# Attention scores in three passes of split queries and keys, in place of fp32 matmuls

## The diff under test

ScalarE's copy of queries and keys now writes the high half, in fp32r, into `ring_hi`. VectorE subtracts it from the PSUM bank and writes the low half into `ring_lo`, at the end of its slot. Both buffers are those of the expert layers' hidden values, so the first write waits for the last matmul of the expert layer. The scores of each block of columns are made in three passes, with both heads in each pass. `qk_done`, for which TensorE waits, now comes from VectorE, and `qk_hi_done` from ScalarE.

```diff
--- before.py
+++ after.py
@@ -181,12 +181,12 @@
             return m[:, at:at + 2 * PC].rearrange("p (h c) -> p h c", c=PC)
 
         xg_flat = xg_mem[:].rearrange("p k q c -> p (k q c)")
-        qk_sb = [xg_flat[:, k * HALF:(k + 1) * HALF] for k in range(2)]
-        s_sb = [by_head(xg_flat, 2 * HALF + k * 2 * PC) for k in range(2)]
+        qk_hl = [[m[:, 0, k * HALF:(k + 1) * HALF] for m in (ring_hi, ring_lo)] for k in range(2)]
+        s_sb = [by_head(xg_flat, k * 2 * PC) for k in range(2)]
         p_sb = [by_head(big, k * 2 * PC) for k in range(2)]
         pt_sb = [by_head(m, 0) for m in (y_mem, yout_mem[:].rearrange("p k q d -> p (k q d)"))]
         ctx_sb = [big[:, 4 * PC + k * SEQ:4 * PC + (k + 1) * SEQ] for k in range(2)]
-        assert 4 * PC + 2 * SEQ == 2 * WIDE and 2 * PC <= 2 * BLOCK and 2 * HALF + 4 * PC <= XR * BQ * REC
+        assert 4 * PC + 2 * SEQ == 2 * WIDE and 2 * PC <= 2 * BLOCK and 4 * PC <= XR * BQ * REC
 
 
         pair = [ctx.enter_context(nc.psum_tensor(f"pair{k}", [P, 2 * HALF], F32)) for k in range(4)]
@@ -236,7 +236,7 @@
         lat_mm, lat_hi_done, lat_lo_done = sem("lat_mm"), sem("lat_hi_done"), sem("lat_lo_done")
 
         v_mm, v_done = sem("v_mm"), [sem("v0_done"), sem("v1_done")]
-        qk_mm, qk_done, s_mm, max_done, exp_done = (sem("qk_mm"), sem("qk_done"), sem("s_mm"), sem("max_done"), sem("exp_done"))
+        qk_mm, qk_hi_done, qk_done, s_mm, max_done, exp_done = (sem("qk_mm"), sem("qk_hi_done"), sem("qk_done"), sem("s_mm"), sem("max_done"), sem("exp_done"))
         rec_done, pn_done, t_mm = sem("rec_done"), sem("pn_done"), sem("t_mm")
 
         pt_done = [sem("pt_act"), sem("pt_dve")]
@@ -627,9 +627,11 @@
                     if n > 0:
                         pe.wait_ge(max_done, 2 * n)
                     for q0, keys, dst in ((P, SEQ, slice(P, PC)), (0, P, slice(0, P))):
-                        for j in range(2):
-                            m = qk_sb[k][j * HD:(j + 1) * HD, :]
-                            last = T.matmul(s_bank[j][:, dst], m[:, q0:q0 + P], m[:, SEQ:SEQ + keys], start=True, stop=True)
+                        for a, b in ((0, 1), (1, 0), (0, 0)):
+                            for j in range(2):
+                                q, key = (qk_hl[k][m][j * HD:(j + 1) * HD, :] for m in (a, b))
+                                last = T.matmul(s_bank[j][:, dst], q[:, q0:q0 + P], key[:, SEQ:SEQ + keys],
+                                                start=q0 > 0 and b == 1, stop=a == b, skip_group_check=True)
                     last.then_inc(s_mm, 1)
                 if live(i):
                     n, k, b, h = i, i % 2, i // PAIRS, i % PAIRS
@@ -870,10 +872,10 @@
                     act.wait_ge(qk_mm, n + 1)
 
                     if n == 0:
-                        act.wait_ge(cw_done, BLOCKS)
+                        act.wait_ge(l2_lo_done, STEPS)
                     if n >= 2:
                         act.wait_ge(s_mm, n - 1)
-                    A(qk_sb[k], qk_bank, ACT.Copy).then_inc(qk_done, 1)
+                    A(qk_hl[k][0], qk_bank, ACT.Copy).then_inc(qk_hi_done, 1)
 
             for dst, src in ((cent[:], centroids), (bp_col[:], bp), (wp_t_sb[:], wp_t), (router_w[:, 0:D], wp)):
                 act.dma_start(dst, src).then_inc(small_loaded, 16)
@@ -1303,6 +1305,11 @@
                         for m in range(2):
                             dve.wait_ge(y_stored[m], 16 * BQ * len(range(m, BLOCKS, 2)))
                     V.tensor_copy(pt_sb[k][:, 1, :], t_bank[1][:, 0:PC]).then_inc(pt_done[1], 1)
+                if live(i + 4):
+                    n, k = i + 4, i % 2
+                    dve.wait_ge(qk_hi_done, n + 1)
+                    hi, lo = qk_hl[k]
+                    V.tensor_tensor(lo, qk_bank, hi.bitcast(F32), ALU.subtract).then_inc(qk_done, 1)
                 if i > 0 and i % PAIRS == 0:
                     b = i // PAIRS - 1
                     dve.wait_ge(o_mm, i)
```

## The program it belongs to

```python
latent_kv = x @ w_kv_down
kv = latent_kv @ w_kv_up
k, v = (kv[..., :HD], kv[..., HD:])
k = k.reshape(Bx, Tx, N_HEAD, HEAD_SIZE)
v = v.reshape(Bx, Tx, N_HEAD, HEAD_SIZE)
q = (x @ w_q).reshape(Bx, Tx, N_HEAD, HEAD_SIZE)
scale = HEAD_SIZE ** (-0.5)
att = jnp.einsum('bqhd,bkhd->bhqk', q, k) * scale
causal = jnp.tril(jnp.ones((Tx, Tx), dtype=bool))
att = jnp.where(causal, att, -jnp.inf)
att = jax.nn.softmax(att, axis=-1)
y = jnp.einsum('bhqk,bkhd->bqhd', att, v)
y = y.reshape(Bx, Tx, HD)
return y @ w_out
```

## The kernel as it stood

| | before |
|---|---|
| time, median of 3 runs | 1163.33 us (1161.24 to 1164.51) |
| the profiled execution's own time | 1163.07 us |
| its span | 1161.3 us |
| PE busy | 906.1 us (78%) |
| DVE busy | 816.6 us (70%) |
| ACT busy | 680.2 us (59%) |
| POOL busy | 537.6 us (46%) |
| share of PE in the chain that ended last | 67% |
| share of DVE in that chain | 18% |
| PE, 640 to 720 us (attention) | 78.98 us busy of 80, granted clock 1.00 |
| DVE, 640 to 720 us | 53.02 us busy of 80 |
| ACT, 640 to 720 us | 56.33 us busy of 80 |

### Profiler output for the unedited kernel

The page is one execution under the profiler, slowest core; times in us unless marked ns, Lnnn a source line. Parts: engine busy times, 40 slices in busy tenths (PEclk is TensorE's granted clock), DMA queues, the critical chain, the costliest instruction groups (busy, mean ns, idle before and its releaser), DMA issues.

```text
span 1161.3 us, 21164 instructions
## 1 busy us (share of the span) xinstructions
PE 906.1 (78%) x6217; PEld 735.9 (63%) x6217; DVE 816.6 (70%) x3204; ACT 680.2 (59%) x1928; POOL 537.6 (46%) x606
## 2 busy tenths in 40 slices
PE   3340099999799999999999999999953302999991
PEld 3340077777678878887888788888743201777771
DVE  6888468888576666666666666666558881788883
ACT  6220077777567677776776777777742201777771
POOL 1366626655644444434444444344404564466554
PEclk9665589999999999999999999999976655999996
DMA  9816547787270000000000000000000116577774
GB/s 329 315 45 214 206 145 230 245 274 236 80 252 1 2 1 2 1 1 2 2 1 2 2 2 1 2 1 3 1 1 31 45 42 224 174 241 247 258 228 137
DMA packets 58545, 122.67 MB, mean 106 GB/s; under 512 B 8248, under 2 KB 33216, under 8 KB 51520
## 3 DMA queue, kind: packets, MB, share of 16 engines
q1 hardware_dynamic: 47712, 100.38, 25.8%
q0 software_dynamic: 9984, 20.73, 5.2%
q10 hardware_dynamic: 736, 0.22, 0.1%
HBM read 77.67 MB, written 43.63 MB: 104 GB/s over the span
## 4 chain that ended last, share of the span: by engine, by line
PE 67%; DVE 18%; issue 6%; POOL 3%; ACT 2%; DMA 2%; SPq 0%; POOLq 0%; DVEq 0%; ACTq 0%
PE pair L632 9%; PE pair L647 9%; PE pair L681 7%; PE pair L658 7%; PE pair L568 4%; PE pair L570 4%; PE pair L569 4%; PE pair L537 3%; PE pair L539 3%; PE pair L538 3%; PE pair L548 3%; PE pair L549 3%; PE pair L556 3%; PE pair L564 2%; PE pair L525 2%
## 5 line engine op out<-in xcount | busy, mean ns | idle before, releaser
L457 POOL TENSOR_TENSOR big<-big,row_rec 128x256 f32<-128x256 f32 (+1 forms) x256 | 206.1, 826 | 305.5 <-DVE row_rec L1295 305.5
L855 ACT ACTIVATE big<-xg_mem,neg_max 128x128 f32<-128x128 f32 (+1 forms) x512 | 226.8, 444 | 147.2 <-DVE neg_max L1278 147.2
L431 POOL DMA_INDIRECT pair_out<-yout_mem,row_i x184 | 188.2, 1023 | 159.5 <-DVE yout_mem L1180 116.5
L423 POOL DMA_INDIRECT lists<-rec,pos_i x128 | 127.8, 998 | 141.2 <-DVE pos_i L1053 104.6
L792 ACT ACTIVATE big<-pair,bias_at 128x512 f32<-128x512 f32 x184 | 126.7, 689 | 74.3 <-PE pair L539 70.3
L1161 DVE TENSOR_TENSOR ring_lo<-big,ring_hi 128x512 fp32r<-128x512 f32 x184 | 127.4, 693 | 54.6 <-ACT ring_hi L797 44.8
L1278 DVE CUSTOM_DVE_ANT_0 xg_mem<-pair,later 128x128 f32<-128x128 f32 (+1 forms) x512 | 151.8, 352 | 15.3 <-PE pair L632 15.1
L632 PE MATMUL pair<-xg_mem 64*128 64x256 f32 (+1 forms) x1024 | 118.8, 351 | 0.5 <-DVE neg_max L1278 0.5
L1295 DVE RECIPROCAL row_rec<-row_sum 128x4 f32<-128x4 f32 x128 | 22.7, 177 | 137.1 <-ACT big L855 137.1
L632 PEld LDWEIGHTS pair<-xg_mem 64*128 64x128 f32 x1024 | 88.5, 186 | 39.4 <-issue 31.4
L681 PE MATMUL pair<-ident,big 128*128 128x128 f32 x768 | 104.6, 272 | 2.4 <-POOL big L457 2.4
(11 more groups left out here) (241 smaller groups left out, 2240.5 us busy)
## 6 DMA issues: line engine op xcount, KB each, us to landing
wring_mem<-wrec SPq DMA_DIRECT2D x46, 1024.0 KB, 6.4
lists<-empty SPq DMA_DIRECT2D x46, 264.0 KB, 4.9
xg_mem<-lists SPq DMA_DIRECT2D x46, 264.0 KB, 2.8
stage_mem<-pair_out SPq DMA_DIRECT2D x16, 512.0 KB, 6.8
wrec<-wring_mem SPq DMA_DIRECT2D x4, 1024.0 KB, 10.9
wrec<-att_w SPq DMA_DIRECT2D x4, 1024.0 KB, 12.2
pair_out<-yout_mem,row_i POOLq DMA_INDIRECT x184
x_tok<-in_x SPq DMA_DIRECT2D x4, 512.0 KB, 11.0
```

Source lines behind the costliest of these rows:

```text
L423: G.indirect_dma_start(lists[f][:, :], bass.IndirectOffsetOnAxis(ap=pos_i[n % 2][:, k, i:i + 1], axis=0), rec[:, g * WT + i, :], None).the ...
L431: G.indirect_dma_start(pair_out[:, :], to, yout[n % 2][:, q, :], None).then_inc(y_stored[n % 2], 16)
L457: last = G.tensor_tensor(p_sb[k][:, :, cols], p_sb[k][:, :, cols], r, ALU.mult)
L855: last = A(p_sb[k][:, j, cols], s_sb[k][:, j, cols], ACT.Exp, bias=neg_max[:, k, j, t:t + 1], scale=-1.0, accum_out=row_sum[:, k, j, t:t + 1])
```

## Forecast, written ahead of the run

The loop through VectorE and ScalarE was taken to bound the attention: 4.2 us plus 0.6 us of other VectorE work, 4.8 against 4.32 us a slot. About 0.5 us in some 128 slots: 1163.3 + 65 = 1228 us, range 1205 to 1245.

## Timing with the edit

New time over old: 1.0438, so slower.

The changed kernel takes 1213.52 us (median of 4 runs, 1212.60 to 1214.68), the kernel before on the same chips 1162.44 us: a ratio of 1.0438, 95% interval 1.0418 to 1.0458. It is slower by 51 us.

A forecast was written before the change was run, and what follows sets the result against it.

The forecast's parts named there:

- The way and the cause: In attention, VectorE's low half behind ScalarE's high half makes each slot about 0.5 us longer; chance of slower 0.90.
- a ring: In attention, VectorE's maxima, ScalarE's exponentials, VectorE again: a second limit close behind TensorE, 3.19 us before the change.
- The bare ring: One attention slot's loop through VectorE and ScalarE without VectorE's other work: 3.19 us before, 4.2 us after.
- VectorE's other work in the ring: In attention, value copies, low halves of 256 and norm with residual add: 4.7 us in eight slots, 0.6 us each.
- The slot before: An attention slot of the unchanged kernel, counted as 88 in 380 us: 4.32 us each.
- The number: Whole kernel: 1163.3 + 65 = 1228 us, from some 128 attention slots each about 0.5 us longer.
- The slot after the change: An attention slot of the changed kernel, the loop's 4.2 us with 0.6 us of VectorE's other work: 4.8 us.
- TensorE's gain: In the attention's score matmuls, three fp32r passes free 0.4 to 0.5 us of 0.93 us a slot, which becomes waiting.
- about 3.9 us that TensorE would need: TensorE's own time for an attention slot with three passes, against 4.32 us for the slot before the change.
- the way to 1115 us: In attention, low half lands in VectorE's waiting, TensorE keeps 0.4 us a slot: near 1115 us; chance of faster 0.07.

## Looking back

### Why the prediction was right, and where it wasn't

**The way and the cause: right.** The prediction said that a ring stood close behind TensorE: VectorE's row maxima, ScalarE's exponentials and copies, and VectorE again. The low half at its end would make it the limit. The main cause of the measured 51 us is that VectorE's subtraction stands behind ScalarE's copy at the end of the slot, ahead of the next slot's maxima. With the subtraction alone, and the old fp32 matmuls on TensorE, the kernel took 1213.2 us, as long as with the whole change (1213.5). With the three passes alone it took 1163.2 us, the kernel before being at 1162.5. With all of the work, but the subtraction moved into VectorE's wait for the exponentials (and TensorE's projections to their slot's end), it took 1170.6 us, where TensorE's move by itself gave 1217.0. So it is the place in the order that costs nearly all of the time; at the other place the same work left 8 us, whose cause is open.

**The bare ring: nearly right.** For a slot in which VectorE has no other work, 4.2 us were forecast: 3.46 us until ScalarE's high half ends, 0.1 us of hand-over and 0.65 us of subtraction. 4.09 us came, as 3.45, 0.03 and 0.61 us.

**VectorE's other work in the ring: too large.** The prediction put 4.7 us into eight slots, 0.6 us each, for two value copies, two low halves and one norm with the residual add. Eight slots after the change, from a first maximum at 640.55 us to that at 677.03, took 36.48 us; less 8 x 4.09 leaves 3.76 us, 0.47 each. Two things make it less than the durations before the change. The norm's two instructions took 0.74 us together instead of 1.40 (more on this in the last section). And back to back each instruction holds the engine up for less than its duration, a value copy of 0.68 us for 0.60 us.

**The slot before: too long.** The prediction counted 88 slots in 380 us and had 4.32 us. The stretch, 480 to 860 us, ran past the last maximum at 838.8 us, so 20 us of other work were spread over the slots; from the first maximum to the last a slot was 4.14 us.

**The number, in part by luck.** The slot after the change was forecast at 4.8 us and came at 4.54, the slot before was taken as 4.32 us and was 4.14. The two errors go the same way and largely cancel in the difference: 0.48 us, rounded to 0.5, against the measured 0.40. That is why 1228 us is only 14 us too high. With the true slot before and the same ring the sum would have been 4.8 less 4.14, 0.66 us a slot, and near 1247 us in all, above the stated range of 1205 to 1245.

**TensorE's gain: wrong.** The prediction said that three fp32r passes would free 0.4 to 0.5 us of the 0.93 us that the score matmuls were busy, and gave no row for it. They freed 0.01 us: from the scores' start to the next group's 0.84 us instead of 0.85, and with the passes alone the kernel took 1163.2 us against 1162.5. The total didn't suffer, as the ring hid TensorE in either case. But the step "about 3.9 us that TensorE would need" should have read 4.14, and the way to 1115 us that the prediction left open wasn't there: even with the ring out of the way, the passes had nothing to give. The Trainium skill, FP8 and Floating Point Precision, TensorE Precision Notes, says that true fp32 takes four passes through the array. Three instead of four made 0.01 us of difference here; the measurement decides.

### What to carry to other kernels

Where one engine is busy in every slice, look for the second limit before adding work to an engine that seems free: take one slot of that engine, follow it through every engine it waits for until it comes back to its own next slot, and see whether the new work stands inside that loop or in one of its waits. Here VectorE was busy two thirds of the time, and 0.69 us added to it cost 0.40 us a slot at the loop's end, 51 us in all, while with it in the wait for the exponentials the kernel was 8 us longer in all. And measure the prize alone first: with the low half left out, the kernel took 1163.2 us against 1162.5, so the passes had nothing to give.

### What the runs showed that I had not expected

**Three passes of fp32r with 64 rows cost what fp32 did.** 0.84 and 0.85 us for both heads' scores. In the kernel with the passes alone a pass with both heads' 256 columns starts 0.11 to 0.12 us ahead of the next, as one 128-row matmul of 256 columns does in the projections, so the two heads run side by side in the array. The Trainium skill, TensorEngine Tiling (Array Packing), The Solution, says that the array can work as independent tiles; the trace agrees. By the starts of the single matmuls, the three passes with 256 columns took 0.46 us where fp32 took 0.54, and the three with 128 columns 0.38 us where fp32 took 0.32: what the wide part saved, the narrow part lost.

**The norm on VectorE became faster by being pushed back.** Its 30 instructions within the attention took 735 ns each before and 417 ns after the change (by groups within the stretch of the attention):

```profile
L1240 DVE TENSOR_SCALAR xT_r<-x_tok,mean_var,rstd 128x128 f32<-128x128 f32 x30 | 20.9, 735 | 0.0
```

```profile
L1242 DVE TENSOR_SCALAR xT_r<-x_tok,mean_var,rstd 128x128 f32<-128x128 f32 x30 | 11.3, 417 | 0.0
```

That is 9.6 us of VectorE's time given back, inside the ring. In the timelines GpSimd's two multiplies, 1.61 us together, started at 660.90 and the norm's two instructions at 661.20 before, 0.30 us later; after, the multiplies started at 657.55 and the norm at 658.76, 1.21 us later, when they were nearly over. The Trainium skill, SBUF — State Buffer, Who interferes with whom, says that VectorE in a two-port mode, which such an instruction can enter, and GpSimd block each other for whole instructions; the two means agree with that, but no run separated it.
